# Head sums of one pair a chunk split between GpSimd and VectorE in a fused attention and feed-forward kernel

### What does this kernel compute?

```python
# x, ctx: 128 x 64 x 128, float32; 16 heads of 8 dimensions
xn = layernorm(x)
k, v = split_heads(ctx @ Wk.T + bk), split_heads(ctx @ Wv.T + bv)
q = split_heads(xn @ Wq.T + bq)
score = einsum('bhij,bhkj->bhik', k, q) / sqrt(8)
attn = softmax(score, axis=1)             # over the 16 heads
out = einsum('bhik,bhij->bhjk', attn, v)
x = x + project(out, Wo, bo)
h = layernorm(x)                          # then three blocks of
for blk in range(3):                      # linear, layernorm, gelu, linear
    y = gelu(layernorm(linear(h, 2*blk)) * gamma[blk] + beta[blk])
    h = linear(y, 2*blk + 1) + h
return x + h
```

### What does the change do?

In chunks 1 to 12, GpSimd's product for the last pair of the chunk before is cut into two halves of eight heads. Between them GpSimd waits for the exponentials of this chunk's first pair and adds its upper eight heads to its lower eight, into a new buffer `half_sum`. VectorE, in the slot p = 1, takes the maximum of the third pair (until now at the head of slot p = 2), waits for `half_sum` and sums eight elements for each query from it, not sixteen from `probs`. The other three pairs of a chunk are as before.

```diff
--- before.py
+++ after.py
@@ -140,6 +140,7 @@
         v_diag = [sb(f"v_diag{i}", [P, PPC * HEADS * 32]) for i in range(2)]
         negmax = [sb(f"negmax{i}", [P, SEQ], BF16) for i in range(2)]
         probs = [sb(f"probs{i}", [P, BANDS, SEQ, ADJ]) for i in range(4)]
+        half_sum = sb("half_sum", [P, BANDS // 2, SEQ, ADJ])
         zsum = [sb(f"zsum{i}", [P, SEQ]) for i in range(2)]
         rz = [sb(f"rz{i}", [P, SEQ]) for i in range(4)]
         att_t = [sb(f"att_t{i}", [P, 2, CHUNK // 2]) for i in range(2)]
@@ -227,6 +228,7 @@
         s_negmax = sem("s_negmax")
         s_shifted = sem("s_shifted")
         s_exp = sem("s_exp")
+        s_half = sem("s_half")
         s_zsum = sem("s_zsum")
         s_rz = sem("s_rz")
         s_probs = sem("s_probs")
@@ -283,6 +285,10 @@
         def moments_slot(c):
 
             return 2 if isinstance(c, int) and c == 0 else 1
+
+        def halved(c):
+
+            return not isinstance(c, int) or 1 <= c <= 12
 
         def later(t):
 
@@ -496,6 +502,11 @@
                 pool.wait_ge(s_aggr, 3 * k - 6)
                 input_scale()
 
+            def weigh(e, by_query, lo, hi):
+
+                return nc.gpsimd.tensor_tensor(e[:, lo:hi, :, :], e[:, lo:hi, :, :],
+                                               by_query.broadcast_to([P, hi - lo, SEQ, ADJ]), ALU.mult)
+
             def clear(tensor, done):
 
                 for i in range(4):
@@ -524,9 +535,14 @@
                         pool.wait_ge(s_rz, m + 1)
                         e = probs[(p - 1) % 4]
                         by_query = rz[(p - 1) % 4][:, :].unsqueeze(1).unsqueeze(3)
-                        nc.gpsimd.tensor_tensor(e[:, :, :, :], e[:, :, :, :],
-                                                by_query.broadcast_to([P, BANDS, SEQ, ADJ]),
-                                                ALU.mult).then_inc(s_probs, 1)
+                        if p == 0 and halved(c):
+                            weigh(e, by_query, 0, BANDS // 2)
+                            pool.wait_ge(s_exp, n + 1)
+                            nc.gpsimd.tensor_tensor(half_sum[:, :, :, :], probs[0][:, 0:BANDS // 2, :, :],
+                                                    probs[0][:, BANDS // 2:BANDS, :, :], ALU.add).then_inc(s_half, 1)
+                            weigh(e, by_query, BANDS // 2, BANDS).then_inc(s_probs, 1)
+                        else:
+                            weigh(e, by_query, 0, BANDS).then_inc(s_probs, 1)
                     if p == moments_slot(c) and live(c + 3):
                         input_variance(c + 3)
                     input_part(X_VARIANCES, c, p, input_variances)
@@ -830,16 +846,25 @@
                 residual_columns()
 
             def chunk(c, par, half):
+                def maxima(p):
+
+                    n = PPC * c + p
+                    dve.wait_ge(s_scores, n + 1)
+                    if some(n - 1):
+                        dve.wait_ge(s_shifted, n - 1)
+                    nc.vector.tensor_reduce(negmax[p % 2][:, :],
+                                            score_ps[p % 2][:, :].rearrange("p (h k) -> p k h", k=SEQ),
+                                            AX_X, ALU.max, negate=True).then_inc(s_negmax, 1)
+
+                def head_sums(q, src):
+
+                    nc.vector.tensor_reduce(zsum[q][:, :], src.rearrange("p u k s -> p k u s"), AX_XY,
+                                            ALU.add).then_inc(s_zsum, 1)
+
                 for p in range(PPC):
                     n = PPC * c + p
-                    if live(c):
-
-                        dve.wait_ge(s_scores, n + 1)
-                        if some(n - 1):
-                            dve.wait_ge(s_shifted, n - 1)
-                        nc.vector.tensor_reduce(negmax[p % 2][:, :],
-                                                score_ps[p % 2][:, :].rearrange("p (h k) -> p k h", k=SEQ),
-                                                AX_X, ALU.max, negate=True).then_inc(s_negmax, 1)
+                    if live(c) and not (halved(c) and p == 2):
+                        maxima(p)
                     if p == moments_slot(c) and live(c + 3):
                         if not isinstance(c, int) or c + 3 >= 4:
                             dve.wait_ge(s_xnext[1 - par], 16 * (half + par))
@@ -854,9 +879,13 @@
 
                         m = n - 1
                         q = (p - 1) % 2
-                        dve.wait_ge(s_exp, m + 1)
-                        nc.vector.tensor_reduce(zsum[q][:, :], probs[(p - 1) % 4][:, :, :, :].rearrange("p u k s -> p k u s"),
-                                                AX_XY, ALU.add).then_inc(s_zsum, 1)
+                        if p == 1 and halved(c):
+                            maxima(2)
+                            dve.wait_ge(s_half, c)
+                            head_sums(q, half_sum[:, :, :, :])
+                        else:
+                            dve.wait_ge(s_exp, m + 1)
+                            head_sums(q, probs[(p - 1) % 4][:, :, :, :])
                         dve.wait_ge(s_zsum, m + 1)
                         nc.vector.reciprocal(rz[(p - 1) % 4][:, :], zsum[q][:, :]).then_inc(s_rz, 1)
                     if p == 3 and live(c - 2) and not (isinstance(c, int) and c == NCHUNK - 2):
```

### What did one profiled run look like?

One profiled execution on the slowest core, in us unless ns is written; L12 is line 12 of the kernel. 1 busy time (PEld: TensorE's weight loads), 2 busy tenths in 40 slices (PEclk: granted clock), 3 DMA queues, 4 the chain that ended last, 5 costly groups with the idle time before them and its releaser, 6 DMA issues.

```text
span 355.5 us, 13101 instructions
## 1 busy us (share of the span) xinstructions
PE 340.4 (96%) x4807; PEld 255.3 (72%) x4807; DVE 325.9 (92%) x818; ACT 289.9 (82%) x597; POOL 266.1 (75%) x283
## 2 busy tenths in 40 slices
PE   8979999999999999999999989999999999999995
PEld 7445477667667667766766767867888888888874
DVE  7879999999999999999999999978999999988774
ACT  4678888888878878888887878588989999999982
POOL 6537888877977987987799898878777778774231
PEclk9999999999999999999999999999999999999999
DMA  7989566659548746854944500000100001110112
GB/s 199 237 254 258 153 191 207 190 140 264 173 131 228 202 137 192 229 163 139 266 137 126 158 4 2 2 2 2 32 30 30 30 30 48 43 32 30 44 47 89
DMA packets 54530, 43.29 MB, mean 122 GB/s; under 512 B 4624, under 2 KB 48608, under 8 KB 54496
## 3 DMA queue, kind: packets, MB, share of 16 engines
q1 hardware_dynamic: 53920, 42.31, 41.0%
q10 hardware_dynamic: 576, 0.53, 0.5%
HBM read 26.05 MB, written 16.78 MB: 120 GB/s over the span
## 4 chain that ended last, share of the span: by engine, by line
PE 67%; POOL 10%; DVE 9%; ACT 4%; issue 4%; DMA 4%; SPq 1%; DVEq 0%; POOLq 0%; ACTq 0%
PE score_ps L1690 9%; POOL probs L527 7%; PE att_ps L1647 7%; PE score_ps L1590 6%; PE wo_ps L1429 5%; PE score_ps L1441 4%; PE score_ps L1793 3%; PE work L1465 3%; PE work L1786 3%; PE att_ps L1793 3%; PE work L1478 3%; PE work L1471 2%; PE score_ps L1684 2%; DVE st L884 2%; DVE zsum L858 2%
## 5 line engine op out<-in xcount | busy, mean ns | idle before, releaser
L527 POOL TENSOR_TENSOR probs<-probs,rz 128x1024 f32<-128x1024 f32 x64 | 136.3, 2140 | 27.9 <-DVE rz L861 27.8
L570 POOL TENSOR_TENSOR rs<-ve,minus_half 128x4 f32<-128x4 f32 (+1 forms) x47 | 55.6, 1183 | 33.7 <-DVE ve L786 24.3
L858 DVE TENSOR_REDUCE zsum<-probs 128x64 f32<-128x1024 f32 x64 | 77.4, 1209 | 2.5 <-ACT probs L1156 2.5
L1156 ACT ACTIVATE probs<-score_ps 128x1024 f32<-128x1024 f32 x64 | 65.6, 1025 | 13.0 <-PE score_ps L1590 12.2
L840 DVE TENSOR_REDUCE negmax<-score_ps 128x64 bf16<-128x1024 f32 x64 | 75.1, 1175 | 1.1 <-PE score_ps L1441 1.1
L1429 PEld LDWEIGHTS wo_ps<-wo_t,att_t 128*128 128x128 f32 x256 | 37.0, 191 | 13.4 <-issue 12.0
L1647 PE MATMUL att_ps<-probs,v_diag 128*32 128x64 f32 x2048 | 43.3, 224 | 1.2 <-POOL probs L527 0.8
L1252 ACT ACTIVATE z<-score_ps,rs 128x128 f32<-128x128 f32 x152 | 43.5, 382 | 1.1 <-POOL rs L570 1.1
L1690 PEld LDWEIGHTS score_ps<-lin_t,h 128*128 128x128 f32 x304 | 36.9, 191 | 9.9 <-DVE h L937 6.8
L1690 PE MATMUL score_ps<-lin_t,h 128*128 128x128 f32 x304 | 39.6, 278 | 1.3 <-DVE h L937 0.8
L1647 PEld LDWEIGHTS att_ps<-probs,v_diag 128*32 128x32 f32 x2048 | 32.8, 108 | 11.1 <-POOL probs L527 2.8
(11 more groups left out here) (275 smaller groups left out, 692.7 us busy)
## 6 DMA issues: line engine op xcount, KB each, us to landing
q_parts<-parts SPq DMA_DIRECT2D x15, 512.0 KB, 3.6
k_stack<-k_parts SPq DMA_DIRECT2D x30, 256.0 KB, 3.4
q_stack<-q_parts SPq DMA_DIRECT2D x60, 128.0 KB, 3.3
x_all<-in_x SPq DMA_DIRECT2D x16, 256.0 KB, 3.9
ctx_sb<-in_ctx SPq DMA_DIRECT2D x16, 256.0 KB, 3.7
k_parts<-parts SPq DMA_DIRECT2D x16, 256.0 KB, 3.0
out<-x_all SPq DMA_DIRECT2D x15, 256.0 KB, 2.3
q_parts<-parts SPq DMA_DIRECT2D x4, 128.0 KB, 2.3
```

The lines of the kernel that those rows point to most:

```text
L527: nc.gpsimd.tensor_tensor(e[:, :, :, :], e[:, :, :, :], by_query.broadcast_to([P, BANDS, SEQ, ADJ]), ALU.mult).then_inc(s_probs, 1)
L570: nc.gpsimd.tensor_tensor(rs2[v][:, lo:hi], ve2[v][:, lo:hi], minus_half[:, lo:hi], ALU.pow).then_inc(p_rs[v], 1)
L858: nc.vector.tensor_reduce(zsum[q][:, :], probs[(p - 1) % 4][:, :, :, :].rearrange("p u k s -> p k u s"), AX_XY, ALU.add).then_inc(s_zsum, 1)
L1156: nc.scalar.activation(probs[p][:, :, :, :], score_ps[p % 2][:, :].rearrange("p (u s k) -> p u k s", s=ADJ, k=SEQ), ACT.Exp, scale=SCALE). ...
```

### What were the times without the change?

| | |
|---|---|
| time, median of 3 (lowest to highest) | 356.97 us (356.93 to 358.93) |
| profiled execution: its time, its span | 357.28 us, 355.5 us |
| TensorE matmul busy | 340.4 us (96%) |
| VectorE busy | 325.9 us (92%) |
| ScalarE busy | 289.9 us (82%) |
| GpSimd busy | 266.1 us (75%) |
| maximum over heads, L840 VectorE | 64 x 1175 ns |
| sum over heads, L858 VectorE | 64 x 1209 ns |
| reciprocal, L861 VectorE | 64 x 553 ns |
| product, L527 GpSimd | 64 x 2140 ns |
| granted TensorE clock | 1.00 |

### What was expected?

TensorE, busy 151.2 of the attention stage's 151.8 us, was taken to set the pace. Waits of 12 x 0.1 us less 12 x 0.1 given back made about 0 on 356.97 us: 357.2 us predicted, 355.0 to 360.3 in 8 of 10 cases.

### Did it help?

The kernel now needs 1.5% more time.

The changed kernel takes 362.64 us (362.51 to 362.86) against 356.95 us before, each the median of four executions: a ratio of 1.0146, interval 1.0111 to 1.0182. It is 5.7 us slower. The profiled execution has a span of 360.7 us where the one before had 355.5 us, and the granted clock is 1.00 in both, so TensorE runs at its upper level of 2.4 GHz in either and the clock explains nothing.

A forecast was written before the change was run, and what follows sets the result against it.

The forecast's parts named there:

- TensorE sets the pace of the attention stage, VectorE and GpSimd have room: Attention stage of 151.8 us: TensorE busy 151.2, VectorE 149.0, GpSimd 126.3; a chunk takes about 12.6 us.
- GpSimd's added work, put at 1.3 us a chunk, fits: GpSimd per changed chunk: 1.1 us addition and 0.2 us split bring 10.5 to 11.8 us of 12.6.
- VectorE's saving of 0.6 us doesn't arrive: VectorE, first pair's head sum: moved maximum waits 0.8 us for scores; reciprocal comes near 128.3 instead of 127.0.
- TensorE waits about 0.1 us a chunk for the second pair's product: GpSimd's second product ends near 134.75, TensorE wants it at 134.64: about 0.1 us wait in twelve chunks.
- A like amount (1.2 us over the twelve chunks) comes back where TensorE waits for maxima: Eased VectorE gives back 12 x 0.1 us of TensorE's waits for maxima, 2.0 us over 14 chunks.
- The way named for a slower kernel: GpSimd's late reciprocal, variance, products: 0.5 us late per changed chunk, TensorE waits, 363 us; slower by over 1%: 0.13.

### Why was the prediction wrong?

The main cause of the 5.7 us is the place of the third pair's maximum, ahead of the first pair's head sum on VectorE. With that move alone, no half sum and no added work anywhere, the kernel took 368.75 us against 358.08 us (ratio 1.0292); with the whole change except that move it took 359.23 us against the same 358.08 us (ratio 1.0034). The maximum needs scores that TensorE writes late in its slot, so VectorE waits for TensorE (0.97 us a chunk), the first pair's reciprocal comes late, GpSimd's first product, variance and second product start late by it, TensorE waits for the second product (0.34 to 0.43 us), and that wait delays the next chunk's scores, which the maximum waits for. The waits thus form a ring that comes back to itself once a chunk. In the profiled execution twelve chunks take 157.5 us after the change and 152.2 us before (from one values projection to the one twelve chunks on), 13.1 for 12.7 us each: 5.3 us, which is the growth of the span.

- **TensorE sets the pace of the attention stage, VectorE and GpSimd have room.** Right for the kernel before (TensorE busy for 151.2 of 151.8 us). After the change no engine sets it: in a chunk of 13.21 us TensorE was busy for 12.79, VectorE for 12.10 and GpSimd for 11.73. The ring TensorE (4.15 us), VectorE (2.53 us), GpSimd (6.53 us) adds up to the 13.21 us.
- **GpSimd's added work, put at 1.3 us a chunk, fits.** Right. It measured 1.33 us a chunk, and with GpSimd's part of the change alone the time was 358.04 us against 357.81 us (ratio 0.9998).
- **VectorE's saving of 0.6 us doesn't arrive, as the early maximum waits about 0.8 us for its scores.** Right in kind. The sum fell from 1.21 to 0.68 us and the wait was 0.97 us.
- **TensorE waits about 0.1 us a chunk for the second pair's product.** This is the step that failed first: the wait is real, and its size was wrong. From the end of the third pair's scores to TensorE's need of that product the old schedule left 134.64 - 126.00 = 8.64 us. The forecast filled it with 8.75 us (the product ending near 134.75); it measured 137.98 - 128.92 = 9.06 us. So the excess was 0.42 us in this chunk and not 0.11, and 0.51 us in the next one (9.07 for 8.56 us), near the 5.3 / 12 = 0.44 us that a chunk grew by. Most of the missing 0.3 us is on VectorE: with the maximum, half sum and reciprocal put at 1.1, 0.6 and 0.5 us, GpSimd's product was to start 2.3 us after the scores' end, and it started after 0.05 + 1.14 + 0.71 + 0.63 = 2.53 us, the steps being read from start to start. The old trace had the last of them in it, 0.63 us from the reciprocal at 126.46 to the product at 127.09. A difference of two sums near 9 us was taken from terms rounded to 0.1 us.
- **A like amount (1.2 us over the twelve chunks) comes back where TensorE waits for maxima.** Right for that wait, wrong for the time. Between 40 and 220 us those waits, counted at the weight load, fell from 2.0 to 0.4 us, but TensorE's waits for products grew from 1.6 to 9.0 us, counted in the same way. A wait that ends earlier gives nothing back where another one on the same engine ends later.
- **The way named for a slower kernel, 0.5 us a changed chunk and 363 us, is what happened**, with late reciprocal, variance and products in that order. A slower kernel had been given a chance of 0.13. It deserved more: the excess of the chain over the room it had was already positive in the forecast, and it comes back in each chunk.

That the ring costs what it is long was shown from both sides. Shortening VectorE's sum in it by 0.4 us (two heads summed for eight, all else as in the changed kernel) brought 358.15 us against 357.81 us, and lengthening it by 0.53 us (the move alone, with sixteen heads summed for eight) brought the 368.75 us; its span is 5.8 us longer than the changed kernel's (366.5 for 360.7 us), for 12 x 0.53 = 6.4 us put in. Taking the addition and the split from GpSimd, beside the ring, with VectorE summing eight heads straight from the exponentials and leaving out the other eight, left 362.47 us against 358.08 us (ratio 1.0143).

The Trainium skill, "Perfetto Trace Analysis", section "Identifying the Most-Contended Engine", has the engine with the highest occupancy optimised first, though for TensorE it judges the room left by the weight loads and not by the matmuls' busy share. Its section "Optimization Strategy" has one find the gaps between slices on the chosen engine and the semaphore that each waits on. Here the second rule is the one that finds the cause. The shares of busy time hardly moved (TensorE's matmuls 96 to 95%, its weight loads 72 to 71%, VectorE 92 to 89%), and TensorE's gap ahead of the values matmul, 0.34 to 0.43 us a chunk, leads to GpSimd and from there around the ring.

### What carries over to other kernels?

When an instruction is moved ahead on an in-order engine (one that runs its instructions in the order of the program), look for what it waits for and what now waits behind it, and follow that chain until it comes back to the same engine one turn later. If that ring is longer than the turn, the difference is paid in each turn, however idle the engines are. Read each step from start to start, with handovers, and to 0.05 us where two long sums are to be compared; a room that comes out too small by a little is a warning and no rounding matter.

An engine with room can take work over for nothing in time, as GpSimd did here, but a consumer that waits for its result can lose what it saves: with the third pair's maximum back in its old place, VectorE waited 7.4 us for half sums that saved it 6.4 us.

### What did the runs show of the hardware that was not expected?

In the changed kernel a maximum over 1024 elements of PSUM (the memory that TensorE writes to) that VectorE had waited for took 1.23 us, and the next instruction started 1.14 us after it; one that followed a reciprocal without a wait took 1.16 us, and the next started 1.07 us after it (123.37 to 124.44 in the kernel before). The step was 0.07 us longer; against the 1.1 us that the forecast had put for it, it accounts for 0.04 us of the missing 0.3 us. What makes it longer is not shown.

GpSimd's addition of two sets of 512 elements took 1.25 to 1.29 us (1.27 on average), and a half product 1.15 to 1.17 us, where a whole product takes 2.14 us. The addition relieved VectorE of 1.21 - 0.68 = 0.53 us, so the work costs 2.4 times as much on GpSimd as it saves on VectorE. The Trainium skill, "GPSIMD Engine Reference", section "Elementwise — side-by-side cycle accounting", puts a float32 `tensor_tensor` add at 4497 ns on GpSimd and 2293 ns on VectorE for 2048 elements, a factor of 1.96; the direction agrees, though VectorE's operation here is a reduction and not that add.
